# Layer-2 attention: where the causal mask of the first scores is added

## The chip, the cores and the metric

The kernel runs on one core of a Trainium2 chip. The time is device microseconds of one execution. TensorE (PE in the profile, with its weight loads as PEld), VectorE (DVE), ScalarE (ACT) and GpSimd (POOL) each run their own queue in program order and wait for each other on semaphores.

## What is computed

The program is a decoder of four layers, each with attention, cross attention and a feed-forward part. The change lies in layer 2, in the stage that does its attention and its cross attention. Cut to that:

```python
def _L2_attn_ref(x, WQ_w, WQ_b, WK_w, WK_b, WV_w, WV_b, WO_w, WO_b):
    ...
    scores = jnp.einsum('bhqd,bhkd->bhqk', q, k) * (1.0 / math.sqrt(HD))
    causal = jnp.triu(jnp.ones((s, s), dtype=bool), k=1)
    scores = jnp.where(causal, -jnp.inf, scores)
    attn = jax.nn.softmax(scores, axis=-1)
    out = jnp.einsum('bhqk,bhkd->bhqd', attn, v)
    ...
x = _layernorm(x + _L2_attn_ref(x, ...), axis=-1)
x = _layernorm(x + _L2_xattn_ref(x, ctx_512, L2_xattn_Wq, L2_xattn_Wkv_expand, L2_xattn_Wout), axis=-1)
```

There are 4 sequences of 512 tokens and 16 heads of 32 values. The cross attention has the same causal mask and takes its keys and values from `ctx_512`.

## The kernel before

`l2_attn` does both attentions as one stream of eight blocks b, four sequences of the attention and then four of the cross attention. A block has 16 units u, so there are 128 units t = 16 b + u. Each handles four heads at once, which lie in four groups of 32 partitions (`heads`).

Softmax is done from scores that are computed twice. In the step "first" of unit t (u = 4 t4 + m: 128 query rows t4, head group m) TensorE computes scores with the queries on partitions, for `keys` = 128, 256, 384 or 512 keys, and adds the triangle of the mask on the last 128 of them with a second matmul, `k.idb` (identity) times `k.mq` (0 and -1e30), both bf16. VectorE takes the negated row maximum of two heads per instruction straight from PSUM (L2432) into `MX`. After four units "maxparts" splits the maxima into three bf16 parts (L680 to L688), and "maxrows" turns them. In the step "second", 17 units later (`LAG`), TensorE computes the scores again with the keys on partitions, adds the negated maxima by a small bf16 matmul, ScalarE takes the exponential (L2406), and GpSimd sets the upper triangle to zero (L2474). "pv", two units later still, multiplies by V and by ones. "over" divides: reciprocal (L2448) and product (L2451) on VectorE.

`order()` fixes the sequence that every engine follows. In unit t it is: first(t), maxparts where u % 4 = 3, maxrows, pv(t - 19), over, the first half of a product ("begins"), second(t - 17), a step of the ternary weight work of a later stage (L1925, L1944, L1946 on VectorE), the second half of the product, transposes "xt", and late steps (norms, routing for the feed-forward part). Matmuls are recorded under one helper line, L205, and transposes under L210.

What ties the engines together is the ring `S`: PSUM banks 0 to 3 in two pairs, taken in turn by first (j = 0, 1) and by second (j = 0, 1). So second(t - 17) cannot start before the two row maxima of first(t) are done, and first(t + 1) cannot start before the two exponentials of second(t - 17) are:

```python
s = [S.take("s1", n, j, by=((dve, "mx", n, j),)) for j in range(2)]
...
s = [S.take("s2", n, j, by=((act, "p", n, j),)) for j in range(2)]
```

A stage begins only when every engine has finished the one before (`k.stage`).

Of the kernel before, what the change touches and what calls it, by code (L numbers as in the profile page):

```python
# [9 lines left out]
ALU = mybir.AluOpType  # L10
ACT = mybir.ActivationFunctionType
AX = mybir.AxisListType
P = 128
# [2123 lines left out]
def l2_attn(k):  # L2137
# [9 lines left out]
    XB = [k.alloc([512]) for _ in range(2)]  # L2147
    XT = k.alloc([4, 512])
    QT, KT, V, OT = ([k.alloc([4, 512]) for _ in range(2)] for _ in range(4))
    PT = [k.alloc([4, 512]) for _ in range(4)]  # L2150
    NS = k.alloc([4, 32], BF16)
    NM = [k.alloc([512], BF16) for _ in range(2)]
    SEL, stg = k.alloc([4, P], BF16), k.alloc([4, P])
# [112 lines left out]
    def tensor():  # L2266
        part = ternary_pe(k, R)
        for what, n in order():
            b, u = divmod(n, 16)
            if what == "ternary":  # L2270
                next(part, None) if n >= LOADED else None
            elif what == "xt":
                r = quad(R.take("xt", n, by=((act, "xt", n),)))
                pe.wait_ge(dve, "x", n - NT)
                for kk in range(4):
                    t = k.tr(r[:, kk, :], k.X[:, n % NT, kk * P:(kk + 1) * P])
                t.then_inc(*pe.done("xt", n))
            elif what in ("q begins", "k begins"):
                b, m = divmod(n, 4)
                pe.wait_ge(act, "xt", 4 * b + 3)  # L2280
                if b >= 4:
                    pe.wait_ge(dma, "w_" + what[0], 1)
                r = R.take(what[0], n, by=((act, what[0], n),))
                if what[0] == "q" or b < 4:
                    w = WQ if what[0] == "q" else WK
                    for kk in range(2):
                        k.mm(r, w[:, kk, m * P:m * P + P], XT[:, kk, :], kk == 0, False)
            elif what in ("q", "k"):
                b, m = divmod(n, 4)
                r = R.of(what, n)  # L2290
                if what == "q" or b < 4:
                    w = WQ if what == "q" else WK
                    for kk in (2, 3):
                        t = k.mm(r, w[:, kk, m * P:m * P + P], XT[:, kk, :], False, kk == 3)
                else:
                    pe.wait_ge(dma, "ct", b - 4)
                    t = k.mm(r, WK[:, 0, m * P:m * P + P], CT[b - 4], True, True)
                t.then_inc(*pe.done(what, n))
            elif what == "v begins":
                b, t4 = divmod(n, 4)  # L2300
                r = R.take("v", n, by=((act if b >= 4 else dve, "v", n),))
                pe.wait_ge(dma, "w_v", b // 4)
                if b < 4:
                    for kk in range(2):
                        k.mm(r, XT[:, kk, t4 * P:t4 * P + P], WV[:, kk, :], kk == 0, False)
            elif what == "v":
                b, t4 = divmod(n, 4)
                r = R.of("v", n)
                if b < 4:
                    for kk in (2, 3):  # L2310
                        t = k.mm(r, XT[:, kk, t4 * P:t4 * P + P], WV[:, kk, :], False, kk == 3)
                else:
                    pe.wait_ge(dma, "ct", b - 4)
                    t = k.mm(r, CT[b - 4][:, t4 * P:t4 * P + P], WV[:, 0, :], True, True)
                t.then_inc(*pe.done("v", n))
            elif what == "first":
                t4, m = divmod(u, 4)
                keys, _ = seen(t4)
                pe.wait_ge(act, "q", 4 * b + m)
                pe.wait_ge(act, "k", 4 * b + m)  # L2320
                s = [S.take("s1", n, j, by=((dve, "mx", n, j),)) for j in range(2)]
                for g in range(4):
                    k.mm(s[g // 2][:, g % 2, 0:keys], QT[b % 2][heads[g], m, t4 * P:t4 * P + P], KT[b % 2][heads[g], m, 0:keys],
                         True, False)
                for g in range(4):
                    t = k.mm(s[g // 2][:, g % 2, keys - P:keys], k.idb, k.mq, False, True)
                    if g % 2:
                        t.then_inc(*pe.done("s1", n, g // 2))
            elif what == "maxrows":
                r = R.take("mr", n, by=((dve, "mr", n),))[:, 0:64].bitcast(BF16)  # L2330
                pe.wait_ge(dve, "ns", n)
                k.tr(r, NS.rearrange("p a b -> p (a b)")).then_inc(*pe.done("mr", n))
            elif what == "second":
                m, kt = divmod(u, 4)
                _, q0 = seen(kt)
                pe.wait_ge(dve, "mr", 4 * b + 3)
                pe.wait_ge(dve, "sel")
                s = [S.take("s2", n, j, by=((act, "p", n, j),)) for j in range(2)]
                for g in range(4):
                    k.mm(s[g // 2][:, g % 2, 0:512 - q0], KT[b % 2][heads[g], m, kt * P:kt * P + P], QT[b % 2][heads[g], m, q0:512],  # L2340
                         True, False)
                for g in range(4):
                    t = k.mm(s[g // 2][:, g % 2, 0:512 - q0], SEL[heads[g], m, :], NM[b % 2][heads[g], q0:512], False, True)
                    if g % 2:
                        t.then_inc(*pe.done("s2", n, g // 2))
            elif what == "pv":
                m, kt = divmod(u, 4)
                _, q0 = seen(kt)
                if kt == 0:
                    ob = OB.take("o", n // 4, by=((dve, "ot", n // 4),))  # L2350
                    zb = ZB.take("z", n // 4, by=((dve, "rz", n // 4),))
                pe.wait_ge(pool, "pm", n)
                pe.wait_ge(act if b >= 4 else dve, "v", 4 * b + kt)
                pe.wait_ge(pool, "one")
                for g in range(4):
                    k.mm(ob[heads[g], q0:512], V[b % 2][:, kt, 32 * (4 * m + g):32 * (4 * m + g) + 32], PT[n % 4][:, g, 0:512 - q0],
                         kt == 0, kt == 3)
                for g in range(4):
                    t = k.mm(zb[heads[g], q0:512], ONE, PT[n % 4][:, g, 0:512 - q0], kt == 0, kt == 3)
                t.then_inc(*pe.done("pv", n))  # L2360
            elif what == "out begins":
                b, t4 = divmod(n, 4)
                r = R.take("y", n, by=((dve, "z", n),))
                pe.wait_ge(dve, "ot", 4 * b + 3)
                pe.wait_ge(dma, "w_o", b // 4)
                for m in range(2):
                    k.mm(r, OT[b % 2][:, m, t4 * P:t4 * P + P], WO[:, m, :], m == 0, False)
            elif what == "out":
                b, t4 = divmod(n, 4)
                for m in (2, 3):  # L2370
                    t = k.mm(R.of("y", n), OT[b % 2][:, m, t4 * P:t4 * P + P], WO[:, m, :], False, m == 3)
                t.then_inc(*pe.done("y", n))
            else:
                route_pe(k, what, n, R)

    def scalar():
        act.wait_ge(dma, "w_bq", 0)
        act.wait_ge(dma, "w_bk", 0)
        for what, n in order():
# [21 lines left out]
            elif what == "second":  # L2401
                _, q0 = seen(n)
                for j in range(2):
                    act.wait_ge(pe, "s2", n, j)
                    act.wait_ge(pe, "pv", n - 4)
                    nc.scalar.activation(PT[n % 4][:, 2 * j:2 * j + 2, 0:512 - q0], S.of("s2", n, j)[:, :, 0:512 - q0], ACT.Exp, scale=SC  # L2406
                                         ).then_inc(*act.done("p", n, j))
            else:
                route_act(k, what, n, R)
# [1 line left out]
    def vector():  # L2411
        dve.wait_ge(dma, "sel")
        nc.vector.tensor_copy(SEL, stg).then_inc(*dve.done("sel"))
        dve.wait_ge(pool, "ns0")
        part = ternary_dve(k, R)
        for what, n in order():
            b, u = divmod(n, 16)
# [8 lines left out]
            elif what == "first":  # L2426
                i, m = divmod(n, 4)
                keys, _ = seen(i)
                for j in range(2):
                    dve.wait_ge(pe, "s1", n, j)  # L2430
                    dve.wait_ge(dve, "ns", i - 2)
                    nc.vector.tensor_reduce(MX[:, i % 2, 2 * j:2 * j + 2, m], S.of("s1", n, j)[:, :, 0:keys], AX.X, ALU.max, negate=True  # L2432
                                            ).then_inc(*dve.done("mx", n, j))
            elif what == "maxparts":
                dve.wait_ge(dve, "mx", 4 * n + 3, 1)
                dve.wait_ge(pe, "mr", n - 1)
                split3(k, ("ns", n), [NS[:, :, 4 * r:4 * r + 4] for r in range(3)], MX[:, n % 2],
                       mres.rearrange("p (a b) -> p a b", b=4))
# [26 lines left out]

    def gpsimd():
        nc.gpsimd.memset(NS, 0.0).then_inc(*pool.done("ns0"))
        nc.gpsimd.memset(ONE, 1.0).then_inc(*pool.done("one"))
        nc.gpsimd.memset(k.tones, 1.0).then_inc(*pool.done("tones"))
        for what, n in order():  # L2470
# [815 lines left out]
```

## Time and profile before

| | us |
|---|---|
| median of 3 runs | 5159.9 |
| lowest and highest | 5152.36, 5162.22 |
| span of the profiled execution | 5166.4 |
| TensorE, VectorE busy in it | 4480.2 (87%), 3019.7 (58%) |

The span is measured from the first to the last instruction of one execution with the profiler on. It is 6.5 us above the median. The stage `l2_attn` fills the stretch from 2400 to about 3480 us of it.

### The profile page before, as it was taken

How to read it: one execution, taken by the hardware profiler on the slowest of the kernel's cores; microseconds unless marked ns; L12 is line 12 of the kernel's file. 1: busy time of each engine (PE TensorE's matmuls, PEld its weight loads, DVE VectorE, ACT ScalarE, POOL GpSimd, SP SyncE). 2: the span in 40 equal slices, each digit the busy share in tenths (PEclk: the TensorE clock that was granted, in tenths of full speed). 3: DMA queues.
4: the chain of work that ended last, by engine and by line, in shares of the span. 5: the costliest groups of instructions: out<-in, count | busy, mean ns of one | idle time of the engine just before them, and what ended most of it. 6: DMA issues, size and time to landing. Idle time of an engine off the chain costs nothing.

```text
span 5166.4 us, 65665 instructions
## 1 busy us (share of the span) xinstructions
PE 4480.2 (87%) x22935; PEld 2378.7 (46%) x23000; DVE 3019.7 (58%) x5466; ACT 1678.7 (32%) x3306; POOL 1696.2 (33%) x1860
## 2 busy tenths in 40 slices
PE   7996888899999758787999888849999998898688
PEld 6773222244445544554333333325555554343466
DVE  5885777668877976884455565632333232555622
ACT  1112666522113315663222322202212121454422
POOL 1223222100116853552011113455555554111511
PEclk9997999999997678999999999869999999899899
DMA  4330000100000002000011110028999987200000
GB/s 140 99 92 12 2 2 2 63 26 1 0 1 1 1 16 107 1 1 29 31 28 60 32 48 18 18 62 216 238 235 239 217 208 152 89 1 17 3 15 19
DMA packets 154390, 327.67 MB, mean 63 GB/s; under 512 B 25841, under 2 KB 39665, under 8 KB 152498
## 3 DMA queue, kind: packets, MB, share of 16 engines
q1 hardware_dynamic: 106370, 222.50, 13.3%
q0 software_dynamic: 46976, 100.56, 10.0%
q8 instruction: 189, 3.10, 0.3%
q14 instruction: 135, 1.11, 0.1%
q10 hardware_dynamic: 720, 0.40, 0.0%
HBM read 377.91 MB, written 79.30 MB: 88 GB/s over the span
## 4 chain that ended last, share of the span: by engine, by line
PE 65%; DVE 17%; ACT 6%; issue 4%; POOL 4%; DMA 3%; another core or an unknown queue 0%; SPq 0%; DVEq 0%; ACTq 0%; POOLq 0%
PE ps L205 60%; PE ps L210 5%; DVE arena L867 2%; ACT arena L2406 2%; ACT arena L841 1%; DVE ps L1386 1%; DVE ps L1409 1%; DVE arena L2432 1%; DMA moe_y<-arena 1%; DVE arena L248 1%; ACT arena L834 1%; POOL moe_slots L2133 1%; ACT arena L1771 1%; DVE arena L1378 1%; DVE arena L2448 1%
## 5 line engine op out<-in xcount | busy, mean ns | idle before, releaser
L205 PE MATMUL ps<-arena 128*128 128x512 f32 (+19 forms) x18679 | 3929.8, 453 | 391.2 <-ACT arena L1786 54.1
L205 PEld LDWEIGHTS ps<-arena 128*128 128x128 f32 (+6 forms) x18744 | 1856.3, 165 | 2273.5 <-issue 1210.8
L210 PE MATMUL ps<-arena 128*128 128x128 f32 (+2 forms) x3232 | 419.6, 269 | 256.8 <-DVE arena L266 54.6
L210 PEld LDWEIGHTS ps<-arena 128*128 128x128 f32 (+2 forms) x3232 | 342.5, 139 | 426.2 <-issue 191.8
L2890 POOL DMA_INDIRECT moe_y<-arena x191 | 304.8, 1596 | 299.8 <-DVE arena L2859 238.9
L256 POOL TENSOR_SCALAR arena<-arena 128x1 f32<-128x1 f32 x160 | 52.5, 328 | 956.4 <-DVE arena L250 953.6
L2406 ACT ACTIVATE arena<-ps 128x1024 f32<-128x1024 f32 (+3 forms) x256 | 166.6, 703 | 582.9 <-PE ps L205 568.7
L867 DVE TENSOR_REDUCE arena<-ps 128x2 f32<-128x1024 f32 x256 | 303.9, 1219 | 86.5 <-PE ps L205 85.8
L2432 DVE TENSOR_REDUCE arena<-ps 128x2 f32<-128x256 f32 (+3 forms) x256 | 199.2, 820 | 261.2 <-PE ps L205 256.9
L2842 DVE SCALAR_TENSOR_TENSOR arena<-ps,arena 128x128 f32<-128x128 f32 x382 | 103.6, 313 | 411.1 <-ACT arena L2829 325.0
L841 ACT ACTIVATE arena<-ps 128x512 f32<-128x512 f32 x512 | 278.1, 598 | 129.3 <-PE ps L205 124.4
L2474 POOL TENSOR_SCALAR_AFFINE_SELECT arena<-arena 128x512 f32<-128x512 f32 x128 | 82.1, 642 | 709.3 <-ACT arena L2406 709.1
L2829 ACT ACTIVATE arena<-ps 128x192 f32<-128x192 f32 x191 | 63.5, 332 | 689.4 <-PE ps L205 664.4
L205 PE MATMUL ps<-r,r 128*128 128x512 f32 x1024 | 249.4, 406 | 26.2 <-DVE r L3135 24.8
L2859 DVE COPY arena<-ps 128x512 f32<-128x512 f32 x191 | 123.2, 687 | 221.5 <-PE ps L205 221.5
L205 PEld LDWEIGHTS ps<-r,r 128*128 128x128 f32 x1024 | 198.8, 195 | 75.4 <-DVE r L3135 26.5
L2883 POOL DMA_INDIRECT arena<-moe_x,arena x191 | 190.0, 995 | 124.4 <-PE ps L210 81.0
L1700 POOL TENSOR_TENSOR arena<-arena 128x1024 f32<-128x1024 f32 x64 | 164.5, 2590 | 161.7 <-DVE arena L1700 160.5
L353 DVE MAX8 arena<-arena 128x8 f32<-128x512 f32 x304 | 211.3, 695 | 10.5
L351 DVE MATCH_REPLACE8 arena<-arena 128x512 f32<-128x512 f32 x304 | 205.4, 676 | 0.0
L2619 ACT ACTIVATE arena<-ps,arena 128x128 f32<-128x128 f32 (+3 forms) x256 | 132.0, 526 | 127.1 <-DVE arena L2647 126.5
L2644 DVE TENSOR_REDUCE arena<-ps 128x2 f32<-128x256 f32 (+3 forms) x128 | 105.0, 820 | 103.5 <-PE ps L205 103.5
(310 smaller groups left out, 3957.1 us busy)
## 6 DMA issues: line engine op xcount, KB each, us to landing
arena<-in_L_ffn_gu SPq DMA_DIRECT2D x191, 768.0 KB
arena<-in_L_ffn_dn SPq DMA_DIRECT2D x191, 256.0 KB
arena<-in_L_ffn_dn SPq DMA_DIRECT2D x191, 128.0 KB
arena<-in_L_ffn_w SPq DMA_DIRECT2D x64, 256.0 KB
moe_y<-arena SPq DMA_DIRECT2D x34, 256.0 KB
arena<-in_L_ffn_w_gate SPq DMA_DIRECT2D x32, 256.0 KB
arena<-in_L_ffn_w_up SPq DMA_DIRECT2D x32, 256.0 KB
arena<-in_L_ffn_w_down SPq DMA_DIRECT2D x32, 256.0 KB
```

The costliest lines, as they stand in the source:

```text
L205: return self.nc.tensor.matmul(out, lhsT, rhs, start=start, stop=stop, skip_group_check=True)
L210: return self.nc.tensor.transpose(out, in_, ident[0:n, 0:n])
L351: nc.vector.match_replace(k.tw, k.tm8, k.tw if j else s, -3.0e38).then_inc(*(dve.done() if j else dve.done("tfree", n)))
L353: nc.vector.max(k.tm8, k.tw).then_inc(*dve.done())
L841: nc.scalar.activation(PT[v][:, t4].rearrange("p h n -> p (h n)"), S2.of("s2", i, j), ACT.Exp).then_inc(*act.done("p", i, j))
L867: nc.vector.tensor_reduce(MX[:, i % 2, 2 * j:2 * j + 2], S1.of("s1", i, j), AX.X, ALU.max, negate=True).then_inc(*dve.done("mx", i, j))
L1700: return f(o[:, :, 0 if op == ALU.add else 1, :], v[:, :, 0, :], v[:, :, 1, :], op)
L2406: nc.scalar.activation(PT[n % 4][:, 2 * j:2 * j + 2, 0:512 - q0], S.of("s2", n, j)[:, :, 0:512 - q0], ACT.Exp, scale=SC).then_inc(*act.don ...
L2432: nc.vector.tensor_reduce(MX[:, i % 2, 2 * j:2 * j + 2, m], S.of("s1", n, j)[:, :, 0:keys], AX.X, ALU.max, negate=True).then_inc(*dve.done ...
L2619: nc.scalar.activation(JK[g % 2][:, 0:keys], S.of("s", n, g // 2)[:, g % 2, 0:keys], ACT.Exp, bias=SM[:, i % 2, 0, h:h + 1], scale=SC, acc ...
L2883: nc.gpsimd.indirect_dma_start(XG[n % NX], None, XD, bass.IndirectOffsetOnAxis(ap=TT[:, n:n + 1].bitcast(U32), axis=0)).then_inc(rows_in[n ...
L2890: nc.gpsimd.indirect_dma_start(YD[n % 2], bass.IndirectOffsetOnAxis(ap=TT[:, n:n + 1].bitcast(U32), axis=0), YG[n % 4], None, compute_op=A ...
```

## The change

Four things are edited.

The four mask matmuls of each unit go, and the last matmul of each pair of heads now signals VectorE. The row maximum is taken head by head by `tensor_tensor_reduce`: it adds `MASK` (384 zeros, then the triangle) to the scores from PSUM, multiplies by -1, writes the result to a scratch `JK`, and keeps the minimum, which is the negated row maximum. `MASK` is filled once, by a copy on VectorE and a memset on GpSimd. The buffers `PT` of the exponentials get the size that each `kt` needs, which makes room for `MASK` and `JK`.

```diff
--- before.py
+++ after.py
@@ -2147,7 +2147,8 @@
     XB = [k.alloc([512]) for _ in range(2)]
     XT = k.alloc([4, 512])
     QT, KT, V, OT = ([k.alloc([4, 512]) for _ in range(2)] for _ in range(4))
-    PT = [k.alloc([4, 512]) for _ in range(4)]
+    PT = [k.alloc([4, 512 - P * kt]) for kt in range(4)]
+    MASK, JK = k.alloc([512]), [k.alloc([512]) for _ in range(2)]
     NS = k.alloc([4, 32], BF16)
     NM = [k.alloc([512], BF16) for _ in range(2)]
     SEL, stg = k.alloc([4, P], BF16), k.alloc([4, P])
@@ -2318,12 +2319,10 @@
                 keys, _ = seen(t4)
                 pe.wait_ge(act, "q", 4 * b + m)
                 pe.wait_ge(act, "k", 4 * b + m)
-                s = [S.take("s1", n, j, by=((dve, "mx", n, j),)) for j in range(2)]
+                s = [S.take("s1", n, j, by=((dve, "mx", 4 * n + 2 * j + 1),)) for j in range(2)]
                 for g in range(4):
-                    k.mm(s[g // 2][:, g % 2, 0:keys], QT[b % 2][heads[g], m, t4 * P:t4 * P + P], KT[b % 2][heads[g], m, 0:keys],
-                         True, False)
-                for g in range(4):
-                    t = k.mm(s[g // 2][:, g % 2, keys - P:keys], k.idb, k.mq, False, True)
+                    t = k.mm(s[g // 2][:, g % 2, 0:keys], QT[b % 2][heads[g], m, t4 * P:t4 * P + P], KT[b % 2][heads[g], m, 0:keys],
+                             True, True)
                     if g % 2:
                         t.then_inc(*pe.done("s1", n, g // 2))
             elif what == "maxrows":
@@ -2353,10 +2352,10 @@
                 pe.wait_ge(act if b >= 4 else dve, "v", 4 * b + kt)
                 pe.wait_ge(pool, "one")
                 for g in range(4):
-                    k.mm(ob[heads[g], q0:512], V[b % 2][:, kt, 32 * (4 * m + g):32 * (4 * m + g) + 32], PT[n % 4][:, g, 0:512 - q0],
+                    k.mm(ob[heads[g], q0:512], V[b % 2][:, kt, 32 * (4 * m + g):32 * (4 * m + g) + 32], PT[kt][:, g, :],
                          kt == 0, kt == 3)
                 for g in range(4):
-                    t = k.mm(zb[heads[g], q0:512], ONE, PT[n % 4][:, g, 0:512 - q0], kt == 0, kt == 3)
+                    t = k.mm(zb[heads[g], q0:512], ONE, PT[kt][:, g, :], kt == 0, kt == 3)
                 t.then_inc(*pe.done("pv", n))
             elif what == "out begins":
                 b, t4 = divmod(n, 4)
@@ -2403,7 +2402,7 @@
                 for j in range(2):
                     act.wait_ge(pe, "s2", n, j)
                     act.wait_ge(pe, "pv", n - 4)
-                    nc.scalar.activation(PT[n % 4][:, 2 * j:2 * j + 2, 0:512 - q0], S.of("s2", n, j)[:, :, 0:512 - q0], ACT.Exp, scale=SC
+                    nc.scalar.activation(PT[n % 4][:, 2 * j:2 * j + 2, :], S.of("s2", n, j)[:, :, 0:512 - q0], ACT.Exp, scale=SC
                                          ).then_inc(*act.done("p", n, j))
             else:
                 route_act(k, what, n, R)
@@ -2412,6 +2411,9 @@
         dve.wait_ge(dma, "sel")
         nc.vector.tensor_copy(SEL, stg).then_inc(*dve.done("sel"))
         dve.wait_ge(pool, "ns0")
+        nc.vector.tensor_copy(MASK[:, 3 * P:4 * P], k.mq).then_inc(*dve.done("mask"))
+        dve.wait_ge(pool, "mask0")
+        dve.wait_ge(dve, "mask")
         part = ternary_dve(k, R)
         for what, n in order():
             b, u = divmod(n, 16)
@@ -2426,13 +2428,15 @@
             elif what == "first":
                 i, m = divmod(n, 4)
                 keys, _ = seen(i)
-                for j in range(2):
-                    dve.wait_ge(pe, "s1", n, j)
-                    dve.wait_ge(dve, "ns", i - 2)
-                    nc.vector.tensor_reduce(MX[:, i % 2, 2 * j:2 * j + 2, m], S.of("s1", n, j)[:, :, 0:keys], AX.X, ALU.max, negate=True
-                                            ).then_inc(*dve.done("mx", n, j))
+                dve.wait_ge(dve, "ns", i - 2)
+                for g in range(4):
+                    dve.wait_ge(pe, "s1", n, g // 2)
+                    dve.wait_ge(dve, "mx", 4 * n + g - 2)
+                    nc.vector.tensor_tensor_reduce(JK[g % 2][:, 0:keys], S.of("s1", n, g // 2)[:, g % 2, 0:keys], MASK[:, 512 - keys:512],
+                                                   -1.0, 3.0e38, ALU.add, ALU.min, MX[:, i % 2, g, m:m + 1]).then_inc(
+                        *dve.done("mx", 4 * n + g))
             elif what == "maxparts":
-                dve.wait_ge(dve, "mx", 4 * n + 3, 1)
+                dve.wait_ge(dve, "mx", 16 * n + 15)
                 dve.wait_ge(pe, "mr", n - 1)
                 split3(k, ("ns", n), [NS[:, :, 4 * r:4 * r + 4] for r in range(3)], MX[:, n % 2],
                        mres.rearrange("p (a b) -> p a b", b=4))
@@ -2465,6 +2469,7 @@
 
     def gpsimd():
         nc.gpsimd.memset(NS, 0.0).then_inc(*pool.done("ns0"))
+        nc.gpsimd.memset(MASK[:, 0:3 * P], 0.0).then_inc(*pool.done("mask0"))
         nc.gpsimd.memset(ONE, 1.0).then_inc(*pool.done("one"))
         nc.gpsimd.memset(k.tones, 1.0).then_inc(*pool.done("tones"))
         for what, n in order():
```

How the rows move, in unit t = 46 (b = 2, u = 14, keys = 512). TensorE's queue before: the scores, the mask, pv (rows of 32), half a product, second (384):

```order
L205 MATMUL ps<-arena 128x512 [waits l2attn_act_done]
L205 MATMUL ps<-arena 128x512 x3
L205 MATMUL ps<-arena 128x128 x4
L205 MATMUL ps<-arena 32x128 [waits l2attn_pool_done]
L205 MATMUL ps<-arena 32x128 x7
L205 MATMUL ps<-arena 128x512 x2
L205 MATMUL ps<-arena 128x384 [waits l2attn_dve_done]
L205 MATMUL ps<-arena 128x384 x7
L205 MATMUL ps<-arena 128x512 x2
L205 MATMUL ps<-arena 128x512 [waits l2attn_act_done]
```

and with the change:

```order
L205 MATMUL ps<-arena 128x512 [waits l2attn_act_done]
L205 MATMUL ps<-arena 128x512 x3
L205 MATMUL ps<-arena 32x128 [waits l2attn_pool_done]
L205 MATMUL ps<-arena 32x128 x7
L205 MATMUL ps<-arena 128x512 x2
L205 MATMUL ps<-arena 128x384 [waits l2attn_dve_done]
L205 MATMUL ps<-arena 128x384 x7
L205 MATMUL ps<-arena 128x512 x2
L205 MATMUL ps<-arena 128x512 [waits l2attn_act_done]
```

The row of four 128x128 matmuls between the scores and pv is gone; nothing else on TensorE has changed its place.

VectorE's queue in the same unit before: the two row maxima of unit 46 (x2), the division, the residual sum and its statistics:

```order
L2432 TENSOR_REDUCE arena<-ps 128x2 [waits l2attn_pe_done] x2
L2448 RECIPROCAL arena<-ps 128x512 [waits l2attn_pe_done]
L2451 TENSOR_TENSOR arena<-ps,arena 128x512 [waits l2attn_dve_done]
L2459 TENSOR_TENSOR arena<-arena,ps 128x512 [waits l2attn_pool_done,l2attn_pe_done]
L248 BN_STATS arena<-arena 128x6 [waits l2attn_dve_done]
```

and with the change, the same piece (ISA is the name here for the new instruction, and for a second one behind it that writes the 128x1 result):

```order
L2435 ISA arena<-ps,arena 128x512 [waits l2attn_pe_done]
L2435 ISA arena 128x1
L2435 ISA arena<-ps,arena 128x512
L2435 ISA arena 128x1
L2435 ISA arena<-ps,arena 128x512 [waits l2attn_dve_done,l2attn_pe_done]
L2435 ISA arena 128x1
L2435 ISA arena<-ps,arena 128x512 [waits l2attn_dve_done]
L2435 ISA arena 128x1
L2452 RECIPROCAL arena<-ps 128x512 [waits l2attn_pe_done]
L2455 TENSOR_TENSOR arena<-ps,arena 128x512 [waits l2attn_dve_done]
L2463 TENSOR_TENSOR arena<-arena,ps 128x512 [waits l2attn_pool_done,l2attn_pe_done]
L248 BN_STATS arena<-arena 128x6 [waits l2attn_dve_done]
```

Two instructions have become eight. The rows behind them stand in the same order as before.

## Rows read from the trace of the kernel before

**Rows 1.** Busy time by window: counts in brackets, then TensorE's clock, DMA share, GB/s.

```profile
core 0: us, PE busy (x) PEld busy (x) DVE busy (x) ACT busy (x) POOL busy (x), PEclk, DMA share, GB/s
2400.00:3400.00 1000.00, 884.62 (x6312) 368.94 (x6310) 547.96 (x1007) 244.61 (x405) 213.56 (x294) 0.96 0.12 33
3400.00:3480.00 80.00, 13.39 (x55) 10.31 (x56) 25.61 (x99) 3.99 (x11) 50.52 (x52) 0.54 0.18 48
```

**Rows 2.** Waits, 2400 to 3400 us: in total, times, longest.

```profile
DVE arena L2432 <- PE ps L205: 256.9, 98, 12.4
PEld ps L205 <- ACT arena L2406: 82.7, 74, 2.8
...
PEld ps L205 <- DVE arena L2432: 75.6, 63, 4.3
...
PE ps L205 <- DVE arena L2432: 29.5, 30, 3.1
PE ps L205 <- ACT arena L2406: 28.3, 41, 2.1
```

**Rows 3.** Groups by form, 2400 to 3400 us: busy us, mean ns, idle before.

```profile
L205 PE MATMUL ps<-arena 128*128 128x128 bf16 x512 | 52.5, 227 | 0.0
L2432 DVE TENSOR_REDUCE arena<-ps 128x2 f32<-128x1024 f32 x64 | 75.2, 1218 | 75.4 <-PE ps L205 75.4
L2432 DVE TENSOR_REDUCE arena<-ps 128x2 f32<-128x512 f32 x64 | 41.3, 687 | 38.1 <-PE ps L205 38.1
L1946 DVE SCALAR_TENSOR_TENSOR arena<-arena 128x512 bf16<-128x512 f32 x32 | 24.0, 751 | 1.1
L2451 DVE TENSOR_TENSOR arena<-ps,arena 128x512 f32<-128x512 f32 x32 | 22.1, 692 | 1.1
L2041 DVE RECIPROCAL arena<-arena 128x1 f32<-128x1 f32 x13 | 2.0, 155 | 0.7 <-ACT arena L2025 0.7
```

**Rows 4.** Timeline, weight loads of unit 46: mask, pv, second. Start, length.

```profile
2701.18 0.23 PEld L205 LDWEIGHTS ps<-arena 128*128 128x128 bf16 x4 [0.76 <-issue]
2701.51 0.16 PEld L205 LDWEIGHTS ps<-arena 128*32 128x32 f32 x8
2704.00 0.21 PEld L205 LDWEIGHTS ps<-arena 32*128 32x128 f32 x4 [0.76 <-DVE arena L2432]
```

**Rows 5.** Timeline, VectorE, units 46 and 47.

```profile
2701.51 2.36 DVE L2432 TENSOR_REDUCE arena<-ps 128x2 f32<-128x1024 f32 x2 [4.24 <-PE ps L205]
2703.78 3.35 DVE L2448 RECIPROCAL arena<-ps 128x512 f32<-128x512 f32 x1
2707.16 0.69 DVE L2451 TENSOR_TENSOR arena<-ps,arena 128x512 f32<-128x512 f32 x1
2708.68 0.69 DVE L2459 TENSOR_TENSOR arena<-arena,ps 128x512 f32<-128x512 f32 x1 [0.83 <-POOL arena L2480]
...
2710.23 1.19 DVE L2432 TENSOR_REDUCE arena<-ps 128x2 f32<-128x1024 f32 x1
```

**Rows 6.** Timeline, units 42, 43, 51: row maxima, then second's weight loads.

```profile
2672.08 1.82 DVE L2432 TENSOR_REDUCE arena<-ps 128x2 f32<-128x768 f32 x2 [4.57 <-PE ps L205]
2674.57 0.52 PEld L205 LDWEIGHTS ps<-arena 32*128 32x128 f32 x9 [0.76 <-DVE arena L2432]
2678.69 1.82 DVE L2432 TENSOR_REDUCE arena<-ps 128x2 f32<-128x768 f32 x2 [0.80 <-PE ps L205]
2682.46 0.31 PEld L205 LDWEIGHTS ps<-arena 32*128 32x128 f32 x8 [0.76 <-DVE arena L1944]
2736.06 0.76 DVE L2432 TENSOR_REDUCE arena<-ps 128x2 f32<-128x256 f32 x2
2739.83 0.31 PEld L205 LDWEIGHTS ps<-arena 32*128 32x128 f32 x8 [0.76 <-DVE arena L1946]
```

**Rows 7.** Timeline, VectorE, short instructions behind one another.

```profile
3123.98 0.69 DVE L2071 TENSOR_TENSOR arena<-arena 128x512 f32<-128x512 f32 x1
3124.59 0.17 DVE L2075 TENSOR_SCALAR arena<-arena 128x8 uint32<-128x8 f32 x1
3124.66 0.17 DVE L2076 COPY arena<-arena 128x8 f32<-128x8 f32 x1
```

**Rows 8.** Timeline, ScalarE in layer 3: sums that are read out.

```profile
4440.26 0.36 ACT L2619 ACTIVATE arena<-ps,arena 128x128 f32<-128x128 f32 x1
4440.51 0.20 ACT L2619 ACTIVATION_READ_ACCUMULATOR arena<-ps,arena 128x1 f32 x1
4440.61 0.37 ACT L2619 ACTIVATE arena<-ps,arena 128x128 f32<-128x128 f32 x1
```

**Rows 9.** Timeline, VectorE before unit 0.

```profile
2405.69 0.43 DVE L2432 TENSOR_REDUCE arena<-ps 128x2 f32<-128x256 f32 x1 [12.44 <-PE ps L205]
```

## The prediction

> **What bounds the kernel now.** I read the busy time by window first. In the stretch that the change touches TensorE is busy 885 of 1000 us and VectorE 548 [rows 1]. So TensorE carries this stage, but 115 us of it are idle, and the list of waits says whose they are: ScalarE's exponentials and VectorE's row maxima [rows 2]. These are the two sides of the PSUM ring `S`. Weight loads wait for a row maximum 63 times in 128 units, TensorE itself 30 times. The other way round, VectorE stood idle until the scores came before 99 of the 128 pairs of row maxima (98 times here, once more behind a transpose); in the other 29 it came late because it was still at something else.
>
> So there are two kinds of units. In a blocked unit the chain is scores, row maxima, second: in unit 46 the maxima run from 2701.51 for 2.36 us, to 2703.87, and the weight load of second starts at 2704.00 [rows 4, 5]. In a free unit TensorE comes to second later than the maxima are done: in unit 43 they end at 2680.51 and second's weights load at 2682.46, in unit 51 the gap is 3.0 us, in unit 42 only 0.7 [rows 6]. I went through the timeline in this way unit by unit. Of the 111 units that have a second behind them, 43 are blocked (0.15 us or less from maxima to second's matmul), 16 have a gap of 0.2 to 0.7 us, and 52 are free. The 17 units at the head have no second; there, in units 14 and 15, the next unit's scores wait for the maxima in the same way. So 45 units are blocked, and 15 of the head are free.
>
> **What the mask matmuls cost.** They are 512 instructions with 52.5 us of busy time [rows 3], but this overlaps with what stands around it. What TensorE gets back is the time from the mask's first weight load to the next: 2701.51 - 2701.18 = 0.33 us [rows 4]. Ahead of pv the array is switched over twice, from scores to mask and from mask to pv; without the mask it is switched once, so I count all of the 0.33. In the first 19 units no pv follows and I take the width of the four weight loads, 0.23 us. If every unit got this, it would be 109 x 0.33 + 19 x 0.23 = 40 us.
>
> In a blocked unit nothing of this arrives directly. What arrives is that VectorE may start when the second head's scores are there and no longer when its mask is, 0.23 us sooner, and only where it is idle then. That holds in 26 of the 45 blocked units.
>
> **What the new row maxima cost.** Call d the time by which four heads take longer than two pairs did. No row shows the new instruction, so it is bounded. A maximum of 512 elements takes 687 ns and one of 1024 takes 1218 [rows 3], 1.04 ns per element and the same for either form, so d is overhead alone and the same for every number of keys. Two maxima in a row take 2.36 us, less than 2 x 1.218 [rows 3, 5]: 0.08 of each is hidden under the next. A 512-element instruction of two inputs lasts 0.69, but the next one starts 0.61 behind it, and the one after that only 0.07 later [rows 7]. The readout of 128x1 behind each head is a row of its own; ScalarE has the same thing, and there it shifts the next instruction by 0.10 though its own row says 0.20 [rows 8]. So I take 0.61 + 0.08 per head, four of them, and 0.1 for the last readout to finish: 2.86 against 2.36, d = 0.5. Below, if the readouts were free: 4 x 0.61 + 0.08 = 2.52, d = 0.16. Above, if each of the eight ran alone, with the 0.75 of the three-operand form for the head, 0.155 for the readout [rows 3] and 0.035 between them: 3.9, d = 1.5. The middle value stands nearest to the rows that were taken back to back.
>
> **The sum.** Blocked units: 45 x 0.5 - 26 x 0.23 = +16.5 us. The 16 units with a small gap gain next to nothing, -1 together: the maxima now end 0.27 later (0.5 - 0.23), TensorE is there 0.33 sooner, and the gap goes. Free units: 52 x -0.33 and 15 at the head x -0.23, together -20.6. A shift of second is passed on in full, since the exponentials, GpSimd's triangle, the residual sum and the next unit's scores all follow it, and the late maxima of unit 47 hang on that same chain (VectorE stood at 2708.68 until GpSimd was through) [rows 5]. Total 16.5 - 1 - 20.6 = -5 us.
>
> At nothing I count: filling `MASK`, under the 12.4 us that VectorE is idle before unit 0 [rows 9] (uncovered it would be under 1 us, once); the smaller `PT`, which changes addresses and no count of elements; the waits of a head on the scratch two heads back, long done by then. Engines behind VectorE in its queue (division, residual sum, ternary steps) move back by at most d; where that is the path it is counted as blocked. The stage's tail, where GpSimd is busy 51 of 80 us [rows 1], keeps its length and moves with the rest, and so do the later stages, which start when this one is done. Against the profiled execution: 5166.4 - 5 = 5161; against the median of the runs, 6.5 lower: 5155 us.
>
> The slope matters more than the point: between d = 0.4 and 0.8 each 0.1 us of d costs about 5.8 us. The change is even at d = 0.58, faster by over 0.2% (10.3 us, about what a measurement of this kernel can tell from no change) below d = 0.40, and slower by as much above d = 0.75.
>
> **Rivals.**
> First, a cheap readout. If it hides like the 0.08 of a row maximum does, d lies between 0.16 and 0.4 and the sum between -24 and -10: 5136 to 5150, say 5144 us. For it speaks that VectorE's shortest rows start 0.07 apart [rows 7]; against it, that 0.07 is already what I charge.
> Second, the row maxima are on nobody's path, every unit saves its 0.33, and the sum is -40: 5120 us. The 63 and 30 waits [rows 2] speak against it.
> Third, on the other side: the head and its readout do not overlap at all, because the readout needs the last element of the minimum. Then eight instructions pay their full length, 4 x 0.69 + 4 x 0.155 = 3.38 us, d = 1.0. Blocked units cost 45 - 6 = +39, nearly all of the small gaps and 23 of the free units turn blocked and cost +3, and 29 free and 15 head units give back 9.6 + 3.4: +29, 5189 us. It decides from d = 0.75. For it speaks that no row here shows a dependent pair on VectorE without 0.035 between them; against it ScalarE's pair [rows 8], which depends in the same way and overlaps by 0.10.
> On this the Trainium skill has a rule that speaks against the change: "VectorE: DVE Perf Modes", section "The DRAIN you can't avoid", says that the next VectorE instruction does not start before the pipe of the last is empty, and its rules for kernel authors ask for fewer instructions. By that rule the time would be this rival's, 5189. The trace agrees only in part, since the two maxima of unit 46 overlap by 0.08 us. The skill's "Vector Engine (DVE) Microarchitecture Reference", section "Measured stream behaviour on trn2", gives about 75 ns per instruction after overlap; six instructions more would be d = 0.45, an estimate from that page.
> Fourth, VectorE's backlog grows in the last two blocks, where routing fills it and the late pairs pile up, so that free units there turn blocked although d is 0.5. With 20 of them at 0.33 + 0.5 it is 17 us more than the sum, 5172 us.
>
> **How the numbers follow.** Forecast (d from 0.4 to 0.75, -10 to +10): 0.46. Cheap readout: 0.17. No path at all: 0.05. No overlap (d over 0.75): 0.25. Backlog: 0.07. The likeliest gives 5155. Faster by over 0.2% is the cheap readout and the empty path, 0.22; the forecast case is within 0.2%, 0.46; no overlap and most of the backlog are slower, 0.32. The range reaches down into the cheap readout (5140, d = 0.25) and up to the third rival's time (5190, d = 1.0); d up to 1.5, which would be 70 us more, and the empty path are left out, with some 0.2.
>
> **What would show it.** In the profile after: a row per head at about 0.69 us for 512 keys and a row of 128x1 behind each; heads 0.69 apart for 512 keys and 0.29 for 128. d is read from the stretch of four heads against 2.36 and 0.76. VectorE's busy time in the stage should rise by about 60 us, TensorE's fall by some 45. Waits of weight loads for row maxima should rise from 75.6 us to about 95 and pass 75 in number. Unit 51 should come 0.33 us sooner from scores to second, unit 46 0.27 later. It is wrong if heads stand over 0.8 us apart at 512 keys (third rival), under 0.65 (first), or if the free units do not give their 0.33.

## The result, and the profile after

The changed kernel takes 5140.4 us (median of 20 runs, 5134.1 to 5153.1) against 5154.8 us of the kernel before in 20 runs beside them. The ratio is 0.9974, 95% interval 0.9968 to 0.998: 13.4 us faster, between 10 and 16.5 (the two medians themselves stand 14.4 us apart). That lies inside the range, at its lower end, but it is not the case I held likeliest. What came is the first rival, the cheap readout, for which the text said 5144 us, with a chance of 0.17.

First, the stage's busy time, as in [rows 1]: the window, then busy time and count on each engine, the granted clock, DMA share and GB/s.

```profile
2400.00:3400.00 1000.00, 851.94 (x5829) 346.82 (x5827) 581.10 (x1821) 245.98 (x413) 229.84 (x310) 0.95 0.12 34
```

In this window TensorE has 33 us less than in [rows 1] and VectorE 33 more, but the window is fixed and the stage has moved: it now takes in some routing work that stood behind 3400 us before. So I compare whole executions:

```profile
PE 4449.7 (87%) x22488; PEld 2351.3 (46%) x22488; DVE 3039.9 (59%) x6235; ACT 1676.2 (33%) x3306; POOL 1696.8 (33%) x1861
```

TensorE's busy time fell from 4480.2 to 4449.7 us, by 31; the prediction had said 45. VectorE's was to rise by 60; it rose from 3019.7 to 3039.9, by 20, which is near 128 units x 0.17 us = 22, the extra time per unit that is read below. Here are the new instructions by form, in the same stretch as the first row (busy us, mean ns, idle before):

```profile
L2435 DVE CUSTOM_DVE_ANT_0 arena<-ps,arena 128x512 f32<-128x512 f32 x128 | 80.5, 685 | 68.4 <-PE ps L205 68.4
...
L2435 DVE DVE_READ_ACCUMULATOR2_ANT arena<- 128x1 f32 x512 | 42.4, 83 | 0.0
L2435 DVE CUSTOM_DVE_ANT_0 arena<-ps,arena 128x128 f32<-128x128 f32 x128 | 30.2, 287 | 69.7 <-PE ps L205 69.6 <-DVE arena L2435 0.2
```

The head of 512 keys lasts 0.685 us, as the 0.69 of the two-input form in [rows 3] said. The readout is a row of its own, as expected. What decides is where it stands. VectorE's timeline in unit 46 (start, length):

```profile
2691.80 0.69 DVE L2435 CUSTOM_DVE_ANT_0 arena<-ps,arena 128x512 f32<-128x512 f32 x1 [3.73 <-PE ps L205]
2692.41 0.08 DVE L2435 DVE_READ_ACCUMULATOR2_ANT arena<- 128x1 f32 x1
2692.41 0.69 DVE L2435 CUSTOM_DVE_ANT_0 arena<-ps,arena 128x512 f32<-128x512 f32 x1
2693.03 0.08 DVE L2435 DVE_READ_ACCUMULATOR2_ANT arena<- 128x1 f32 x1
2693.03 0.69 DVE L2435 CUSTOM_DVE_ANT_0 arena<-ps,arena 128x512 f32<-128x512 f32 x1
2693.64 0.08 DVE L2435 DVE_READ_ACCUMULATOR2_ANT arena<- 128x1 f32 x1
2693.64 0.69 DVE L2435 CUSTOM_DVE_ANT_0 arena<-ps,arena 128x512 f32<-128x512 f32 x1
2694.25 0.08 DVE L2435 DVE_READ_ACCUMULATOR2_ANT arena<- 128x1 f32 x1
2694.25 3.35 DVE L2452 RECIPROCAL arena<-ps 128x512 f32<-128x512 f32 x1
```

Each readout starts at the same moment as the next head, and the last one at the same moment as the reciprocal. Heads stand 0.61 us apart, which is the bare distance of two instructions of this size in [rows 7]; I had added 0.08 for each readout. From 2691.80 to 2694.33 the four heads take 2.53 us, against 2.36 in [rows 5]. **So d = 0.17 us**, which is my lower bound (0.16) and not the 0.5 that I took. It is the same for every number of keys, as predicted: over the 32 units of each size the median stretch is 0.95, 1.47, 2.00 and 2.53 us against 0.76, 1.29, 1.82 and 2.36.

The waits, as in [rows 2] (in total, times, longest):

```profile
DVE arena L2435 <- PE ps L205: 228.2, 87, 12.1
PEld ps L205 <- DVE arena L2435: 101.3, 75, 4.7
...
PEld ps L205 <- ACT arena L2405: 78.4, 71, 3.0
...
PE ps L205 <- DVE arena L2435: 41.1, 38, 3.3
```

Weight loads now wait 75 times for a row maximum, 101 us together, where it was 63 times and 75.6 us. The forecast was some 95 us and more than 75 times; the time came about, the number just reached 75. Part of TensorE's saved time has turned into waiting for VectorE.

### The profile page after: what moved, and what is told of

Its sections match the earlier page's. It is cut to its first block, busy times and chain, and to the rows that moved or that the text cites. A ratio compares the mean times of both kernels' runs of the same rounds, so it can differ in the third digit from the quotient of the medians.

```text
span 5141.5 us, 65645 instructions
## 1 busy us (share of the span) xinstructions
PE 4449.7 (87%) x22488; PEld 2351.3 (46%) x22488; DVE 3039.9 (59%) x6235; ACT 1676.2 (33%) x3306; POOL 1696.8 (33%) x1861
## 3 DMA queue, kind: packets, MB, share of 16 engines
q1 hardware_dynamic: 106370, 222.50, 13.4%
## 4 chain that ended last, share of the span: by engine, by line
PE 63%; DVE 18%; ACT 6%; POOL 5%; issue 5%; DMA 3%; SPq 0%; DVEq 0%; ACTq 0%; POOLq 0%
PE ps L205 59%; PE ps L210 5%; ACT arena L2405 2%; DVE arena L867 2%; DVE arena L2435 1%; ACT arena L841 1%; DVE ps L1386 1%; DVE ps L1409 1%; DVE arena L248 1%; POOL moe_slots L2133 1%; DMA moe_y<-arena 1%; ACT arena L834 1%; ACT arena L1771 1%; DVE arena L2452 1%; DVE arena L1378 1%
## 5 line engine op out<-in xcount | busy, mean ns | idle before, releaser
L205 PE MATMUL ps<-arena 128*128 128x512 f32 (+18 forms) x18232 | 3898.4, 459 | 399.9 <-ACT arena L1786 50.6
L205 PEld LDWEIGHTS ps<-arena 128*128 128x128 f32 (+7 forms) x18232 | 1826.8, 166 | 2264.2 <-issue 1160.8
L2435 DVE CUSTOM_DVE_ANT_0 arena<-ps,arena 128x512 f32<-128x512 f32 (+3 forms) x512 | 221.1, 487 | 228.5 <-PE ps L205 228.2
L2649 DVE TENSOR_REDUCE arena<-ps 128x2 f32<-128x256 f32 (+3 forms) x128 | 104.9, 819 | 103.8 <-PE ps L205 103.8
```

The source lines that it names most:

```text
L205: return self.nc.tensor.matmul(out, lhsT, rhs, start=start, stop=stop, skip_group_check=True)
L2435: nc.vector.tensor_tensor_reduce(JK[g % 2][:, 0:keys], S.of("s1", n, g // 2)[:, g % 2, 0:keys], MASK[:, 512 - keys:512], -1.0, 3.0e38, ALU ...
```

## The experiments

All times are ratios to the kernel before, run beside each kernel on the same chip. The changed kernel again, e1, e2 and e3 ran beside one another (the kernel before: 5150.9 us), and so did e6, e5, e4 and the kernel before again (5153.6 us).

**The changed kernel again.**

> The changed kernel again, beside the experiments. Its heads stand 0.61 us apart at 512 keys and the readout row lies beside the next head, so d (four heads against two pairs) is 0.17 and not 0.5. Theory A: the sum of the prediction holds with that d: 45 blocked units x 0.17 - 6, the 16 units with a small gap about -5, free units -20.6: -24 us against the kernel before. Theory B: less than the sum arrives, because something gives a part back; the first comparison said -14. The stage l2_attn in the trace shows which: 21 us shorter under A, some 14 under B.

5136.6 us, ratio 0.9975 (0.9965 to 0.9986), -13 us: the result is repeatable. The -24 us of theory A did not come; what the stage shows is told under the kernel before again.

**The gain side alone: no mask matmuls, two maxima of two heads as before.** It computes the maximum over the whole last block, an upper bound of the masked one, which the softmax divides out again; the output is unchanged.

```diff
--- before.py
+++ e1
                 for g in range(4):
-                    k.mm(s[g // 2][:, g % 2, 0:keys], ..., True, False)
-                for g in range(4):
-                    t = k.mm(s[g // 2][:, g % 2, keys - P:keys], k.idb, k.mq, False, True)
+                    t = k.mm(s[g // 2][:, g % 2, 0:keys], ..., True, True)
```

> The kernel before without the four mask matmuls, and with the row maxima of two heads per instruction as before (d = 0); the maximum is then taken over the whole last block of keys, masked ones included, which only shifts the exponent, since the triangle is zeroed after the exponential. Theory A: 45 x 0 - 6, small gaps -5, free units -20.6: -32 us against before, 7 below the changed kernel. Theory B: proportionally less, about -20. Rival C, that the gain does not come from the mask matmuls but from the smaller buffers: 0.

5127.3 us, ratio 0.996 (0.9946 to 0.9974), -21 us, which is theory B. Later I ran the same program once more:

> The kernel before without the four mask matmuls of a unit, row maxima of two heads per instruction as before; output unchanged. The version that beat both kernels once (5127.3, ratio 0.996), for a second interval. Theory A: 5125 to 5130, about 10 us below the changed kernel, which is the price of head by head. Theory B (the first interval was lucky): 5133 to 5137, no distance from the changed kernel.

5128.8 us, ratio 0.9955 (0.9942 to 0.9969), -23 us. So the matmuls are worth 21 to 23 us, less than the 32 of my sum at d = 0. It is also the fastest version of all and beats the changed kernel by some 9 us.

**The cost side alone, without the new instruction.** The kernel before with its mask matmuls, but four plain maxima of one head instead of two of two.

```diff
--- before.py
+++ e2
-                for j in range(2):
-                    dve.wait_ge(pe, "s1", n, j)
+                for g in range(4):
+                    dve.wait_ge(pe, "s1", n, g // 2)
                     dve.wait_ge(dve, "ns", i - 2)
-                    nc.vector.tensor_reduce(MX[:, i % 2, 2 * j:2 * j + 2, m], S.of("s1", n, j)[:, :, 0:keys], ...)
+                    nc.vector.tensor_reduce(MX[:, i % 2, g, m:m + 1], S.of("s1", n, g // 2)[:, g % 2, 0:keys], ...)
```

> The kernel before with its mask matmuls, but the row maxima head by head with the ordinary reduction: four instructions of keys elements instead of two of twice as many, no readout, no second input. Two fixed shares of 0.075 more, d = 0.15: Theory A +7 us, the same as e3_mask_both within 2 us. If the new instruction or its readout has a cost of its own that the trace does not show, e3_mask_both is slower than this by it.

5162.3 us, ratio 1.0023 (1.0013 to 1.0034), +12 us. Its groups by form:

```profile
L2432 DVE TENSOR_REDUCE arena<-ps 128x1 f32<-128x512 f32 x128 | 79.3, 682 | 74.2 <-PE ps L205 74.2
...
L2432 DVE TENSOR_REDUCE arena<-ps 128x1 f32<-128x128 f32 x128 | 28.2, 283 | 75.3 <-PE ps L205 75.3
```

A plain maximum of one head takes 682 ns for 512 keys and 283 for 128; the new instruction takes 685 and 287. The second input and the scratch output cost 3 to 4 ns. Four plain ones take 2.48 us (median of the units with 512 keys), so d is 0.13 here. The other 0.04 to 0.05 us of the new form's d I read as its last readout, which has to end before a waiting engine goes on.

**The cost side with the new instruction.** The changed kernel with the mask matmuls put back, so that the mask is added twice.

```diff
--- after.py
+++ e3
-                    t = k.mm(s[g // 2][:, g % 2, 0:keys], ..., True, True)
+                    k.mm(s[g // 2][:, g % 2, 0:keys], ..., True, False)
+                for g in range(4):
+                    t = k.mm(s[g // 2][:, g % 2, keys - P:keys], k.idb, k.mq, False, True)
```

> The changed kernel with its mask matmuls put back (the triangle is then added twice): the cost side alone. TensorE is as before, VectorE starts no sooner, d = 0.17. Theory A: 45 x 0.17 = +8 us against before (+0.15%), so 30 above the changed kernel. If the cost side is free in effect: 0. Rival C: as fast as the changed kernel.

5162.5 us, ratio 1.0025 (1.0014 to 1.0036), +13 us, no different from the plain one. The price of the change is therefore, as far as intervals of 5 us on either side can tell, that it works head by head, not which instruction does it. Both lie above my count: that gives 45 x 0.17 = 8 us here, inside this run's interval (7 to 19), and 45 x 0.13 = 6 us for the plain form, just below its interval (7 to 18). The gain alone (-21 to -23) and the cost alone (+12 to +13) add up to -8 to -11 us; together they gave -13, no different within the intervals.

**Both halves with plain maxima.** No mask matmuls, four plain maxima per unit (the two diffs above together).

> The kernel before without the four mask matmuls of a unit and with the row maximum taken head by head with the plain reduction from PSUM (four instructions of one head where two of two heads stood). The maximum then includes the keys above the diagonal, an upper bound that softmax divides out again; output unchanged. Theory A (the cost side is the count of heads alone, the new instruction's second input, scratch and readout cost nothing): like the changed kernel, 5137 +- 3. Theory B (the added instruction costs something of its own that the mask-both run hid): 3 to 10 us below the changed kernel.

5138.6 us, ratio 0.9971 (0.9959 to 0.9983), -15 us: like the changed kernel, as the theory of the counted heads said.

**A larger d.** The changed kernel with two 128x1 copies behind each readout, into a scratch `XS` that nobody reads (its allocation is left out below).

```diff
--- after.py
+++ e4
                                                    -1.0, 3.0e38, ALU.add, ALU.min, MX[:, i % 2, g, m:m + 1]).then_inc(
-                        *dve.done("mx", 4 * n + g))
+                        *dve.done())
+                    nc.vector.tensor_copy(XS[:, 2 * g:2 * g + 1], MASK[:, 0:1]).then_inc(*dve.done())
+                    nc.vector.tensor_copy(XS[:, 2 * g + 1:2 * g + 2], MASK[:, 1:2]).then_inc(*dve.done("mx", 4 * n + g))
```

> The changed kernel with two 128x1 copies behind each head's readout, into a scratch nobody reads; output unchanged. It lengthens d, the extra time of four heads against two pairs, by eight copies at 0.07 to 0.10 us each. Theory A (the row maxima set the time in about 45 of 128 units, and each unit turned late adds more): d becomes 0.17 + 0.56 to 0.80, and with the prediction's slope of 5.8 us per 0.1 us the time rises by 32 to 46 us above the changed kernel, 5169 to 5183. Theory B (cover is larger than the blocked count says: the two head-by-head kernels cost 11.5 us for 0.17, so the slope is about 6.8 us per 0.1): 38 to 54 us, 5175 to 5191. Theory C (VectorE's row maxima are on nobody's path, the loss of head-by-head comes from something else, such as the second pair's signal): under 10 us above the changed kernel.

5178.2 us, ratio 1.0043 (1.003 to 1.0057), +22 us. The timeline in unit 46:

```profile
2696.77 0.69 DVE L2435 CUSTOM_DVE_ANT_0 arena<-ps,arena 128x512 f32<-128x512 f32 x1 [3.59 <-PE ps L205]
2697.38 0.08 DVE L2435 DVE_READ_ACCUMULATOR2_ANT arena<- 128x1 f32 x1
2697.38 0.15 DVE L2438 COPY arena<-arena 128x1 f32<-128x1 f32 x1
2697.45 0.15 DVE L2439 COPY arena<-arena 128x1 f32<-128x1 f32 x1
2697.51 0.68 DVE L2435 CUSTOM_DVE_ANT_0 arena<-ps,arena 128x512 f32<-128x512 f32 x1
```

A copy costs 0.06 to 0.07 us of distance where a readout costs none. The four heads take 3.02 us, d = 0.67. The time stands 36 us above that of the changed kernel (0.0069 of 5155, give or take 8), or 7 us per 0.1 us of d; the prediction's slope, 5.8 per 0.1, gives 29 for this step. The expectation had said 32 to 46 (theory A), and theory C, nobody's path, under 10. The waits:

```profile
PEld ps L205 <- DVE arena L2439: 137.5, 85, 5.2
...
PE ps L205 <- DVE arena L2439: 64.5, 54, 3.7
```

Both kinds of wait have grown again. Of the 111 units with a second behind them, 43 were blocked in the kernel before, 51 are in the changed one and 62 here.

**The kernel before again**, for its profile.

> The kernel before once more, for its profile and for a second interval. All theories: ratio 1.000 within 0.2%. What it is to tell: whether the span of the layer-2 attention stage (1005.6 us in the one profile of before, 2391.3 to 3396.9) is typical. If yes, the change gives 21 to 24 us inside the stage and the medians lose some of it elsewhere; if the stage here is 8 to 12 us shorter, the first profile of before was a long one and the stage difference is that of the medians, 14.

5153.1 us, ratio 1.0002 (0.9993 to 1.0011). From its start (2387.6 us) to its last residual sum (3386.2) the stage `l2_attn` takes 998.6 us in this profile, and took 1005.6 (2391.3 to 3396.9) in the one that the prediction was made from; the routing behind it, some 60 us more, is not counted in these numbers. The two agree to 0.1 us per unit up to unit 109 and part company after it. The windows 2390 to 3110 and 3110 to 3400 us, first of the profile before the prediction, then of this one:

```profile
2390.00:3110.00 720.00, 656.51 (x4592) 268.32 (x4591) 373.60 (x603) 179.99 (x283) 91.94 (x141) 0.98 0.14 41
3110.00:3400.00 290.00, 236.27 (x1742) 104.92 (x1738) 174.78 (x405) 66.90 (x127) 121.62 (x153) 0.88 0.09 24
```

```profile
2390.00:3110.00 720.00, 657.78 (x4614) 268.10 (x4616) 376.42 (x605) 178.07 (x281) 91.73 (x141) 0.98 0.13 40
3110.00:3400.00 290.00, 227.71 (x1726) 102.49 (x1718) 173.77 (x412) 68.28 (x130) 129.59 (x161) 0.90 0.10 27
```

The first two rows agree. In the last 290 us TensorE's granted clock was 0.88 of full speed in one execution and 0.90 in the other, of the same program: 0.02 x 290 = 5.8 us, an estimate of the clock's part in the 7 us. Whether the clock or a wait parted the two first is not shown. With the changed kernel's two profiles (984.6 and 981.8 us for the same stretch of the stage) the gain inside the stage is 14 to 17 us against this profile, and 21 to 24 against the first. The 13 us of the runs agree with this one. The 25 us between the spans of the first pair of profiles do not measure the change.

## Why the prediction was right, and why its likeliest case was not

**d was mis-sized, and that is the step that failed.** The text put it so: "So I take 0.61 + 0.08 per head, four of them, and 0.1 for the last readout to finish", d = 0.5. Measured: 0.61 per head, nothing for the first three readouts, 0.08 for the last to finish, d = 0.17. The 0.08 per head came from VectorE's short rows, which start 0.07 apart [rows 7], and from an analogy, ScalarE's sum, whose readout shifts the next instruction by 0.10 [rows 8]. The bounds were right, the choice between them was not. By my own slope the 0.33 too much are worth 19 us. In differences the range went from -20 to +30 us against the base of 5159.9, so -13 lies well inside it.

**The third rival** (no overlap, 5189) is refuted: it wanted heads over 0.8 us apart. The Trainium skill's rule, "VectorE: DVE Perf Modes", section "The DRAIN you can't avoid", that an instruction waits until the pipe of the last is empty, does not hold in these rows: heads of 0.69 start 0.61 apart. The same page, in "Two Vector instructions with no wait between them", to which that section points, lets an instruction start early unless its operands begin in another group of 32 partitions than those before it, and counts the accumulator read as an instruction of its own. That is the section I should have weighed; all operands here begin at partition 0, and the trace agrees. The skill's figure of about 75 ns per instruction ("Vector Engine (DVE) Microarchitecture Reference", "Measured stream behaviour on trn2") fits the added copies (0.06 to 0.07), and does not fit the readouts (none).

**Blocked units did what was said.** At d = 0.17 such a unit should end 0.17 later, or, where VectorE had been idle, 0.17 - 0.23 = -0.06. In unit 46 the weight loads of scores and second are these, first before, then after:

```profile
2700.08 0.34 PEld L205 LDWEIGHTS ps<-arena 32*128 32x128 f32 x8 [0.99 <-ACT arena L2406]
```

```profile
2690.60 0.34 PEld L205 LDWEIGHTS ps<-arena 32*128 32x128 f32 x8 [0.99 <-ACT arena L2405]
...
2694.45 0.57 PEld L205 LDWEIGHTS ps<-arena 32*128 32x128 f32 x12 [1.01 <-DVE arena L2435]
```

With second at 2704.00 before [rows 4] it was 3.92 us from the one to the other, and now it is 3.85. Unit by unit (from the end of one unit's exponentials to the end of the next's), against the second profile of before, I find -0.02 to -0.06 in 25 of the 43 blocked units and +0.15 to +0.20 in 12. In the runs of one side nearly all of these 37 show +0.13 (plain heads) or +0.17 to +0.20 (new instruction, mask kept); without the mask matmuls nearly all of the 25 show -0.22 and of the 12 show nothing. In the other six, all from unit 109 on, steps between -0.7 and +1.55 us are of the clock's size (below). All 43 together come to +2.5 us; my formula gives 43 x 0.17 - 26 x 0.23 = +1.3.

**Free units gave 0.33, but not all of them.** Unit 51, which the prediction named, does exactly that. Its weight loads of scores and second, before and then after:

```profile
2735.30 0.92 PEld L205 LDWEIGHTS ps<-arena 32*128 32x128 f32 x20 [0.76 <-ACT arena L2406]
...
2739.83 0.44 PEld L205 LDWEIGHTS ps<-arena 32*128 32x128 f32 x12 [0.76 <-DVE arena L1946]
```

```profile
2725.46 0.59 PEld L205 LDWEIGHTS ps<-arena 32*128 32x128 f32 x16 [0.76 <-ACT arena L2405]
...
2729.66 0.44 PEld L205 LDWEIGHTS ps<-arena 32*128 32x128 f32 x12 [0.76 <-DVE arena L1946]
```

4.53 us have become 4.20. But 50 free units together gave 12.8 us where 50 x 0.33 = 16.5 was counted. Two things were missed. In the 16 of them with u % 4 = 0 each gave 0.22 and not 0.33. There the turned maxima ("maxrows"), a 128x128 matmul in bf16 like the mask's, stand between mask and pv, so I read the missing 0.11 as the change of form ahead of pv, which stays: 16 x 0.11 = 1.8 us. And in five units (23, 67, 80, 83, 99) TensorE did not wait for the row maxima, but further on for another result of VectorE, the division or the residual sum: what the mask gave back was waited out there. This is the wait in unit 67, before (second profile) and then after (second profile):

```profile
2845.15 0.16 PEld L205 LDWEIGHTS ps<-arena 128*32 128x32 f32 x8 [0.52 <-DVE arena L2451]
```

```profile
2834.07 0.16 PEld L205 LDWEIGHTS ps<-arena 128*32 128x32 f32 x8 [0.82 <-DVE arena L2455]
```

I had sorted the units by one wait only. That is 1.5 us. Units 17 and 18, which have no pv, gave 0.19 each, 0.3 us less together. The small rest is TensorE's clock (below).

**Small gaps and head.** The small-gap units (17 in this profile, I had counted 16) gave 3.4 us; I had put about 5 at this d. The 17 units at the head gave 1.0 and not 3.5. Four of them are blocked and not two, as I had read: behind units 6 and 7, as behind 14 and 15, the next scores' weights load 0.12 us after the maxima. Seven of them did save 0.19 to 0.22 each, near the 0.23 of the weight loads; most others saved less, and in the last three the clock took about 1 us back (2470 to 2490 us: granted 0.86 and 0.62 in the two stretches of 10 us, where it was 1.00 and 0.66 before).

**The sum.** By the same classes, relative to the stage's start: +2.5 - 3.4 - 12.8 - 1.0 = -14.7 us, and -13.4 from the runs. The prediction's own sum at the lower end of d was -24, so 10 to 11 us of gain that it still had never came: 3.7 in the free units, 2.5 at the head, 1.6 and 1.2 in the other two classes, and 1.3 between this profile and the runs. The forecast of -5 missed by 8 us only because an error of 19 us in d ran against this one of 10.6. Another 5.1 us of the distance between 5155 and 5140 is the base: the three runs that I started from had a median of 5159.9, the twenty beside the changed kernel 5154.8.

**The second rival** (nobody's path, -40) is refuted by the last two experiments of d: +0.13 or +0.17 cost 12 us, and +0.5 more cost 36. **The fourth** (backlog) is not seen: from d = 0.17 to 0.67 eleven more units turn blocked (51 to 62), and only 3 of them (106, 123, 127) lie in the last two blocks. Smaller `PT`, other addresses and filling `MASK` cost nothing that can be measured: e3 has them and e2 has not, and they agree.

## What to carry to other kernels

A second instruction that only reads out an accumulator need not cost any distance between the instructions around it, only its own end for whoever waits for the result; before charging it, ask whether the rows at hand show a *pair on the same engine*, and if only another engine has one, give the free readout as much weight as the charged one. When units are sorted into those that gain and those that do not, sort them by every wait that follows the saved time, not by one. And before moving a mask to another engine ask whether the step needs it at all: a row maximum only has to be an upper bound (one near enough for the exponentials not to vanish, as it is for these inputs), and leaving the mask out gave 21 to 23 us, where moving it gave 13.

## What the runs showed of the hardware

**The readout is free for the instruction behind it, not for who waits for its result.** `DVE_READ_ACCUMULATOR2_ANT` (83 ns, 512 rows in the changed kernel's first profile) starts in the same nanosecond as the next VectorE instruction in 429 cases, also when that is a reciprocal, and within 0.02 us of it in 32. In the other 51 the next one started later; 32 of these are the first instruction of "maxparts", which needs the result and starts 0.12 us behind the readout's start. The 128x1 copies in the same place cost 0.06 to 0.07 us each. And four heads with readouts end at 2.53 us where four plain ones end at 2.48; blocked units show it, +0.18 against +0.13 us.

**TensorE's clock falls at other places when the work moves.** In the first 720 us of the stage the granted clock is 1.00 in nearly every stretch of 10 us, with a few stretches below, where it went to its lower level (1.2 GHz) for some microseconds. Here are 2630 to 2650 us of the kernel before (second profile), and then of the changed one (its second profile):

```profile
2630.00:2640.00 10.00, 9.81 (x68) 4.05 (x64) 5.94 (x5) 3.45 (x4) 1.28 (x3) 1.00 0.19 39
2640.00:2650.00 10.00, 8.04 (x54) 3.33 (x54) 4.88 (x12) 2.28 (x4) 2.57 (x5) 1.00 0.14 31
```

```profile
2630.00:2640.00 10.00, 8.04 (x39) 3.30 (x39) 6.75 (x20) 2.58 (x4) 2.61 (x4) 0.83 0.00 0
2640.00:2650.00 10.00, 8.46 (x55) 3.53 (x53) 5.05 (x16) 2.28 (x4) 2.81 (x4) 1.00 0.16 39
```

0.83 over 10 us is 1.7 us of work at full clock that TensorE did not get; in the changed kernel unit 39, which is a free one, therefore came 1.25 us *later* than before, while unit 31 came 1.65 us sooner, since a stretch of lower clock that lay there (2580 to 2590: 0.66 before, 0.85 after) had shrunk. The run without mask matmuls shows the same two units moved by +1.25 and -1.56. Even the kernel with four plain heads, where nothing on TensorE was changed, has 0.83 at 2640 to 2650. Such steps of 1 to 2 us are as large as the saving of four or five units. Summed over stretches of 10 us, what the clock withheld in the first 720 us of the stage is 12.5 us in the kernel before and 14.4 in the changed one. In the last third I can't separate it from the rest: there the clock is 0.88 to 0.90 in the kernel before and 0.86 in the changed one, but that window (3110 to 3400 us) takes in 25 to 31 us behind the changed kernel's last residual sum, where TensorE does little (busy 4 of the last 20 us). What sets the moment of such a fall was not tried and stays open, and with it the exact split of the last few microseconds.
